# Router products for two tiles at a time, and both norms from one variance

### Which function is being tuned?

```python
def _layernorm(x, axis=-1, eps=1e-05):
    m = jnp.mean(x, axis=axis, keepdims=True)
    v = jnp.var(x, axis=axis, keepdims=True)
    return (x - m) / jnp.sqrt(v + eps)

# _L0_ffn_ref: D = 64, ROUTER_H = 32, E = 6
rh = jax.nn.relu(features @ router_w1 + router_b1)
expert_logits = jax.nn.softmax(rh @ router_w2 + router_b2, axis=-1)
...
# _L1_ffn_ref: EPS_RMS = 1e-06
def _rmsnorm(v, w):
    return v * jax.lax.rsqrt(jnp.mean(v * v, axis=-1, keepdims=True) + EPS_RMS) * w
h = _rmsnorm(x, ln1_w)
...
h = h + _L0_attn_ref(_layernorm(h, axis=-1), ...)
h = h + _L0_ffn_ref(_layernorm(h, axis=-1), ...)
h = h + _L1_attn_ref(_layernorm(h, axis=-1), ...)
h = h + _L1_ffn_ref(_layernorm(h, axis=-1), ...)
```

### Which lines change?

The first router now gathers two tiles: each gives two hidden products of 64 rows by 32 columns, and the four results stand on the partitions 0, 32, 64 and 96 of two banks. The relus handle 64 partitions at once, and one set of four logit products with 24 columns follows for the pair, in place of four with 12 for each tile. The logit bias is no longer a row of ones in the hidden tile; VectorE adds it as it copies the logits out, once for each tile of the pair. In the double norm VectorE copies the centred tile to SBUF, GpSimd squares it, and ScalarE takes both factors from the one variance v: exp(-0.5 ln(v + 1e-5)) and exp(-0.5 ln((1 + 1e-6) v + 1e-11)), the second being the product of both norms. VectorE multiplies the centred tile with each. The loads of the router's weights and biases are laid out anew.

```diff
-b_r1 = sbuf(stack, "b_r1", [D + RH0, 1])
-w_r2 = sbuf(stack, "w_r2", [128, 2 * E0])
+b_r1 = sbuf(stack, "b_r1", [128, 1])
+w_r2 = sbuf(stack, "w_r2", [128, 4 * E0])
+b_r2 = sbuf(stack, "b_r2", [128, E0])
...
-            small.append((w_r2[D * h:D * h + RH0, E0 * h:E0 * h + E0], ap["rw2"]))
-            small.append((w_r2[D * h + RH0:D * h + RH0 + 1, E0 * h:E0 * h + E0], ap["rb2"]))
+            for n in range(2):
+                rows = slice(D * h + RH0 * n, D * h + RH0 * n + RH0)
+                small.append((w_r2[rows, E0 * (2 * n + h):E0 * (2 * n + h) + E0], ap["rw2"]))
+                small.append((b_r1[rows, :], ap["rb1"]))
...
-            (b_r1[0:RH0, :], ap["rb1"]), (b_r1[D:D + RH0, :], ap["rb1"]),
+            (b_r2[:, :], ap["rb2"]),
...
-                        bank_read = s["var_scaled"] if twice is not None else s["logged"]
+                        bank_read = s["rms_logged"] if twice is not None else s["logged"]
                         pe.wait_ge(bank_read.sem, bank_read.at(t - 2))
                         nc.tensor.matmul(bank[SUM[u]][:, 0:wide(t)], table("mean"), sq[:, u, 0:wide(t)],
                                          start=True, stop=True).then_inc(s["summed"].sem, 1)
...
                     if -1 in stages and layer_norm:
-                        pe.wait_ge(s["normed"].sem, s["normed"].at(t + 2 - RING))
+                        bank_read = s["copied"] if twice is not None else s["normed"]
+                        pe.wait_ge(bank_read.sem, bank_read.at(t + 2 - RING))
                         nc.tensor.matmul(bank[(slot + 2) % RING][:, 0:wide(t + 2)], table("center"), src[:, cols(t + 2)],
                                          start=True, stop=True).then_inc(s["centred"].sem, 1)
-                    if 3 in stages and router == 1:
+                    if 3 in stages and group_done(t - 2):
+                        m = (t - 2) // 2
                         pe.wait_ge(s["normed"].sem, s["normed"].at(t - 2))
-                        pe.wait_ge(s["relued"].sem, s["relued"].at(t - 3))
-                        pe.wait_ge(s["odd_relued"].sem, s["odd_relued"].at(t - 3))
-                        for b in range(2):
-                            rows = slice(D * b, D * b + D)
-                            mm = nc.tensor.matmul(bank[HIDDEN[b]][D * b:D * b + RH0, 0:wide(t - 2)], w_r1[rows, :],
-                                                  keep[rows, cols(t - 2)], start=True, stop=True)
+                        pe.wait_ge(s["relued"].sem, s["relued"].at(m - 1))
+                        pe.wait_ge(s["odd_relued"].sem, s["odd_relued"].at(m - 1))
+                        for k in range(t - 1 - 2 * m):
+                            for b in range(2):
+                                rows = slice(D * b, D * b + D)
+                                q0 = D * b + RH0 * k
+                                mm = nc.tensor.matmul(bank[HIDDEN[b]][q0:q0 + RH0, 0:wide(2 * m + k)], w_r1[rows, :],
+                                                      keep[rows, cols(2 * m + k)], start=True, stop=True)
                         mm.then_inc(s["hidden"].sem, 1)
-                    if 4 in stages and router == 1:
-                        pe.wait_ge(s["relued"].sem, s["relued"].at(t - 3))
-                        pe.wait_ge(s["odd_relued"].sem, s["odd_relued"].at(t - 3))
-                        pe.wait_ge(s["logits_out"].sem, s["logits_out"].at(t - 4))
+                    if 4 in stages and group_done(t - 3):
+                        m = (t - 3) // 2
+                        pe.wait_ge(s["relued"].sem, s["relued"].at(m))
+                        pe.wait_ge(s["odd_relued"].sem, s["odd_relued"].at(m))
+                        pe.wait_ge(s["logits_out"].sem, s["logits_out"].at(m - 1))
                         g = wide(t - 3) // 4
                         for n in range(4):
-                            mm = nc.tensor.matmul(scores(1 - u)[0:g, n * 2 * E:(n + 1) * 2 * E],
-                                                  rh[:, 1 - u, n * g:n * g + g], w_r2[:, :], start=True, stop=True)
+                            mm = nc.tensor.matmul(scores(0)[0:g, n * 4 * E:(n + 1) * 4 * E],
+                                                  rh[:, m % 2, n * g:n * g + g], w_r2[:, :], start=True, stop=True)
                         mm.then_inc(s["scored"].sem, 1)
...
-                    if 0 in stages:
+                    if 0 in stages and twice is None:
...
+                    if 1 in stages and twice is not None:
+                        act.wait_ge(s["rms_scaled"].sem, s["rms_scaled"].at(t - 2))
+                        nc.scalar.activation(lg2[:, u, 0:wide(t)], bank[SUM[u]][:, 0:wide(t)], ACT.Ln, bias=both_eps,
+                                             scale=1.0 + RMS_EPS).then_inc(s["rms_logged"].sem, 1)
                     if 1 in stages:
                         act.wait_ge(s["logged"].sem, s["logged"].at(t))
-                        rstd_read = s["mean_square"] if twice is not None else s["normed"]
-                        act.wait_ge(rstd_read.sem, rstd_read.at(t - 2))
+                        act.wait_ge(s["normed"].sem, s["normed"].at(t - 2))
                         nc.scalar.activation(rstd[:, u, 0:wide(t)], lg[:, u, 0:wide(t)], ACT.Exp, scale=-0.5).then_inc(s["scaled"].sem, 1)
-                    if 2 in stages and twice is not None:
-                        act.wait_ge(s["mean_square"].sem, s["mean_square"].at(t - 1))
-                        act.wait_ge(s["rms_scaled"].sem, s["rms_scaled"].at(t - 3))
-                        nc.scalar.activation(lg2[:, 1 - u, 0:wide(t - 1)], ms[:, 1 - u, 0:wide(t - 1)], ACT.Ln, bias=rms_eps).then_inc(s["rms_logged"].sem, 1)
-                        act.wait_ge(s["rms_logged"].sem, s["rms_logged"].at(t - 1))
-                        act.wait_ge(s["rms_normed"].sem, s["rms_normed"].at(t - 3))
-                        nc.scalar.activation(rms[:, 1 - u, 0:wide(t - 1)], lg2[:, 1 - u, 0:wide(t - 1)], ACT.Exp, scale=-0.5).then_inc(s["rms_scaled"].sem, 1)
-                    if 3 in stages and router == 1:
-                        act.wait_ge(s["hidden"].sem, s["hidden"].at(t - 2))
-                        act.wait_ge(s["scored"].sem, s["scored"].at(t - 4))
-                        nc.scalar.activation(rh[D:D + RH0, u, 0:wide(t - 2)], bank[HIDDEN[1]][D:D + RH0, 0:wide(t - 2)], ACT.Relu,
-                                             bias=b_r1[D:D + RH0, :]).then_inc(s["odd_relued"].sem, 1)
+                    if 1 in stages and twice is not None:
+                        act.wait_ge(s["rms_logged"].sem, s["rms_logged"].at(t))
+                        act.wait_ge(s["rms_normed"].sem, s["rms_normed"].at(t - 2))
+                        nc.scalar.activation(rms[:, u, 0:wide(t)], lg2[:, u, 0:wide(t)], ACT.Exp, scale=-0.5).then_inc(s["rms_scaled"].sem, 1)
+                    if 3 in stages and group_done(t - 2):
+                        m, h = (t - 2) // 2, RH0 * (t - 1 - (t - 2) // 2 * 2)
+                        act.wait_ge(s["hidden"].sem, s["hidden"].at(m))
+                        act.wait_ge(s["scored"].sem, s["scored"].at(m - 2))
+                        nc.scalar.activation(rh[D:D + h, m % 2, 0:wide(t - 2)], bank[HIDDEN[1]][D:D + h, 0:wide(t - 2)], ACT.Relu,
+                                             bias=b_r1[D:D + h, :]).then_inc(s["odd_relued"].sem, 1)
                 straight(NT, body, LAST, first=-1, unroll=UNROLL)
...
             def _(pool):
...
                     nc.gpsimd.memset(rh[:, :, :], 0.0).then_inc(ones_set, 1)
-                    pool.wait_ge(ones_set, 1)
-                    for at in (RH0, D + RH0):
-                        nc.gpsimd.memset(rh[at:at + 1, :, :], 1.0).then_inc(ones_set, 1)
-
-                if router == 1:
-                    pool.wait_ge(ones_set, 3)
                 if router:
                     nc.gpsimd.memset(logits[:, :, :], 0.0).then_inc(logits_clear, 1)
+
+                def body(t, slot, stages):
+                    u = slot % 2
+                    if 0 in stages:
+                        pool.wait_ge(s["copied"].sem, s["copied"].at(t + 1))
+                        pool.wait_ge(s["summed"].sem, s["summed"].at(t - 1))
+                        got = cent[:, (slot + 1) % 4, 0:wide(t + 1)]
+                        nc.gpsimd.tensor_tensor(sq[:, 1 - u, 0:wide(t + 1)], got, got, ALU.mult).then_inc(s["squared"].sem, 1)
+                if twice is not None:
+                    straight(NT, body, LAST, first=-1, unroll=UNROLL)
...
+                    if LAST in stages and group_done(t + 1 - LAST):
+                        r = t + 1 - LAST
+                        m = r // 2
+                        dve.wait_ge(s["scored"].sem, s["scored"].at(m))
+                        g = wide(r) // 4
+                        for k in range(r + 1 - 2 * m):
+                            at = 8 * (2 * m + k)
+                            dst = logits[0:g, at:at + 8, :].rearrange("p (b j) e -> p j b e", b=2)
```

(65 more changed lines are left out.)

### What did one profiled run look like?

The page is one execution under the profiler, slowest core; times in us unless marked ns, Lnnn a source line. Parts: engine busy times, 40 slices in busy tenths (PEclk is TensorE's granted clock), DMA queues, the critical chain, the costliest instruction groups (busy, mean ns, idle before and its releaser), DMA issues. The chain is left out here.

```text
span 2473.4 us, 52117 instructions
## 1 busy us (share of the span) xinstructions
PE 2182.3 (88%) x21354; PEld 1134.7 (46%) x21354; DVE 1750.5 (71%) x2174; ACT 1264.0 (51%) x2369; POOL 196.2 (8%) x228
## 2 busy tenths in 40 slices
PE   4799999999988699988866999997859999999999
PEld 2366666666643222236633666664523333333333
DVE  0377777777744466649976888885477777777777
ACT  1655555555545344463375888886423333333332
POOL 0021111111110000001101111110000000000000
PEclk8799999999999799999997999998579999999999
DMA  8000000000000000000000000000100000000000
GB/s 265 1 2 2 2 2 2 2 2 2 2 1 1 1 1 1 1 0 3 3 1 1 2 2 2 2 2 2 38 3 9 9 5 9 9 9 9 9 5 13
DMA packets 9919, 26.93 MB, mean 11 GB/s; under 512 B 4564, under 2 KB 7636, under 8 KB 8660
## 3 DMA queue, kind: packets, MB, share of 16 engines
q1 hardware_dynamic: 5328, 16.46, 1.9%
q10 hardware_dynamic: 4356, 7.14, 1.1%
HBM read 18.81 MB, written 4.78 MB: 10 GB/s over the span
## 5 line engine op out<-in xcount | busy, mean ns | idle before, releaser
L1256 ACT ACTIVATE e_silu<-banks 128x984 f32<-128x984 f32 (+3 forms) x209 | 207.1, 991 | 429.4 <-PE banks L1194 427.5
L1283 DVE TENSOR_TENSOR e_prod<-banks,e_silu 128x984 f32<-128x984 f32 (+3 forms) x209 | 247.0, 1182 | 141.1 <-ACT e_silu L1256 132.4
L827 DVE TENSOR_TENSOR a_sc<-banks,const 128x1168 f32<-128x1168 f32 x128 | 175.4, 1370 | 150.2 <-PE banks L674 150.2
L1287 DVE TENSOR_TENSOR e_hg<-banks,e_prod 128x984 f32<-128x984 f32 (+3 forms) x209 | 246.9, 1181 | 7.2
L1194 PE MATMUL banks<-normed,e_w 64*128 64x492 f32 (+2 forms) x836 | 228.8, 624 | 0.0
L1219 PE MATMUL banks<-e_hg,e_w 128*64 128x492 f32 (+2 forms) x836 | 218.3, 601 | 0.7 <-DVE e_hg L1287 0.7
L1199 PE MATMUL banks<-normed,e_w 64*128 64x492 f32 (+2 forms) x836 | 208.0, 574 | 0.3 <-DVE e_prod L1283 0.3
L1656 ACT ACTIVATE s_pr<-s_pr,s_mx 128x128 f32<-128x128 f32 x512 | 156.6, 392 | 18.4 <-DVE s_mx L1717 18.4
L687 PE MATMUL banks<-a_sc,a_xt 128*64 128x292 f32 x1024 | 154.9, 423 | 0.8 <-ACT a_gs L768 0.8
L751 ACT ACTIVATE a_relu<-banks 128x584 f32<-128x584 f32 x128 | 84.1, 657 | 108.0 <-PE banks L643 105.1
L445 PE MATMUL banks<-n_sq,const 128*128 128x492 f32 (+1 forms) x190 | 115.8, 697 | 22.0 <-ACT n_sq L495 21.7
(11 more groups left out here) (234 smaller groups left out, 4084.4 us busy)
## 6 DMA issues: line engine op xcount, KB each, us to landing
image<-in_x SPq DMA_DIRECT2D x4, 2048.0 KB, 16.9
out_h<-resid SPq DMA_DIRECT2D x18, 246.0 KB, 2.0
resid<-in_txt ACTq DMA_DIRECT2D x1, 4096.0 KB, 18.8
e_w<-in_w SPq DMA_DIRECT2D x4, 340.0 KB, 5.6
w_tok<-in_wtok SPq DMA_DIRECT2D x2, 400.0 KB, 5.1
spare<-in_const ACTq DMA_DIRECT2D x1, 713.0 KB
c_raw_pick<-in_const SPq DMA_DIRECT2D x1, 704.0 KB, 8.0
const<-in_const ACTq DMA_DIRECT2D x1, 701.0 KB
```

The source lines that it names most:

```text
L827: nc.vector.tensor_tensor(sc[:, ring, :, :], psum[:, SCB:SCB + 4, 0:W], table("causal")[:, 0:W].unsqueeze(1).broadcast_to([128, 4, W]), AL ...
L1256: nc.scalar.activation(silu[0:n, :, 0:w], psum[0:n, AB:AB + 2, 0:w], ACT.Silu).then_inc(s["silu"].sem, 1)
L1283: nc.vector.tensor_tensor(prod[0:n, :, 0:w], psum[0:n, BB:BB + 2, 0:w], silu[0:n, :, 0:w], ALU.mult).then_inc(s["product"].sem, 1)
L1287: nc.vector.tensor_tensor(hg[0:n, at % RING, :, 0:w], psum[0:n, SPB:SPB + 2, 0:w], prod[0:n, :, 0:w], ALU.mult).then_inc(s["gated"].sem, 1)
```

### What were the times without the change?

| What | Value |
|---|---|
| Time, median of 3 runs | 2477.25 us (2476.35 to 2480.32) |
| The profiled execution: its time, its span | 2475.18 us, 2473.4 us |
| TensorE (PE), busy in the span | 2182.3 us (88%) |
| VectorE (DVE) | 1750.5 us (71%) |
| ScalarE (ACT) | 1264.0 us (51%) |
| GpSimd (POOL) | 196.2 us (8%) |
| n2, 722 to 794 us: PE, DVE, ACT busy; granted clock | 69.9, 28.5, 47.2 us of 72; 0.97 |
| n4, 1258 to 1314 us: PE, DVE, ACT busy; granted clock | 32.7, 47.3, 53.0 us of 56; 0.94 |
| GpSimd's product of two tiles of 128x584 (L812) | 1429 ns |

### What did the forecast say?

The prediction took TensorE to pace the first-router norm pass and ScalarE to be nearly full in the double norm. Router pass -18 us, double norm -11 us and loads +1.5 us summed to -28 us: 2449 us, between 2441 and 2462.

### What happened to the run time?

Run time went down by 1.1%.

The changed kernel took 2448.11 us (median of 4 runs, 2443.07 to 2452.01) against 2476.8 us for the kernel before (median of 4 runs, 2471.0 to 2480.32), a ratio of 0.9889 with a 95% interval of 0.9866 to 0.9912: 28.7 us less.

A forecast was written before the change was run, and what follows sets the result against it.

The forecast's parts named there:

- The router pass would lose 18 us: First-router norm pass: hidden and logit products issued once for two tiles, plus two memsets gone, together -18 us.
- 16 by a period from 3.66 to near 2.8 us: First-router norm pass: TensorE's period per tile falls from 3.66 to near 2.8 us, about 16 us in 19 tiles.
- 1.9 by two memsets: First-router norm pass: two memsets of 1.9 us ahead of the first product go.
- four 64x32 products, two and two on the same rows, run at once: First-router hidden products: if the four overlap, twice the columns at 0.21 ns cost what one tile costs now, 0.95 us.
- The double norm would lose 11 us: Double norm: 0.6 us off each of 19 tiles, -11 us.
- a period of 2.3 us set by ScalarE: Double norm: ScalarE's four operations, 2.2 us, give 2.3 us a tile with jitter, against 2.91 us before.
- VectorE's three operations cost about 2.0 us: Double norm: VectorE falls from four operations to three, about 2.0 us a tile.
- GpSimd's square, taken at 1.2 us, is hidden behind the buffers: Double norm: GpSimd takes the square, about 1.2 us for 492 columns, hidden behind buffers of four.
- the 2.2 us that the prediction had for its four operations: Double norm: ScalarE's four operations at about 0.55 us each give 2.2 us a tile.
- The loads would cost 1.5 us: Ahead of the first norm: three more small loads before the text load, 0.55 us an issue, cost +1.5 us.
- Sum -28 us: Whole kernel: router pass, double norm and loads together give -28 us, 2449 us.
- Slower, because the products on the same rows run one after another and GpSimd and VectorE slow each other to over 3.6 us a tile: Router pass and double norm: neither gains, while loads cost 3 us; about 2485 us, chance of slower 0.02.

### Why was the prediction right, and where its terms were off?

The main cause of the measured outcome is that TensorE, which paces the first router's norm pass, has one set of hidden products and one set of logit products for two tiles instead of one each. The pass fell from 78.2 to 60.5 us and TensorE's busy time in it from 73.0 to 55.8 us. Issuing just these products twice, all else left as changed, took 15.2 of the 17.7 us back, and at full clock 1.52 of the 1.83 us that a pair of tiles had lost (7.32, 5.49 and 7.01 us a pair before, after and with the products doubled). A further 1.9 us are two memsets that no longer stand ahead of the first product. The second part of the outcome is the double norm, 8.5 us shorter; put alone into the kernel before, it took the pass from 64.0 to 55.7 us.

- *The router pass would lose 18 us: 16 by a period from 3.66 to near 2.8 us, 1.9 by two memsets.* It held, in size too, though the size owes something to chance: two traces with the old pass have 78.2 and 80.7 us, three with the new one 60.5, 62.2 and 62.2 us, by the granted clock at the ends of the pass. The period came to 2.75 us, and the first product started 0.97 us after the pass began, 2.90 us before. The step that could have failed was that four 64x32 products, two and two on the same rows, run at once. Their eight passes of 492 columns took 0.96 us; four took 0.95 us before.
- *The double norm would lose 11 us, by a period of 2.3 us set by ScalarE.* It lost 8.5 us at 2.55 us a tile. What failed is the step that VectorE's three operations cost about 2.0 us and that GpSimd's square, taken at 1.2 us, is hidden behind the buffers. They cost 2.55 us with the waits inside them. A product of two SBUF operands grew from 0.66 to 1.47 us beside the square, and VectorE became the pace, without a gap; in the same pass the same product took 0.66 us once the squares were over. With the two products reading the centred tile from PSUM, same operations and same shapes, the product took 0.66 us, the square fell from 1.36 to 1.00 us, the period to 2.13 us and the pass from 55.5 to 48.7 us. ScalarE then sets the pace, near the 2.2 us that the prediction had for its four operations. So the change gave away 6.8 us by the place of one operand. The Trainium skill has this as a rule in "SBUF — State Buffer", section "SBUF: two separate sides": a GpSimd operation that reads SBUF and a VectorE operation with two SBUF inputs share a port pair by an exclusive lock, and whoever comes second blocks. The traces agree: the product of 1.47 us ends 0.53 us after the square, and the first product, which starts 0.16 us ahead of the square, keeps its 0.65 us. By that rule the prediction would have had VectorE's product wait for the rest of the square.
- *The loads would cost 1.5 us.* This term was too small: the first norm began 3.0 us later in the changed kernel, and 3.9 to 5.3 us later in three other kernels with the same loads, while the kernel with the old loads stood at 61.7 us. Three issues of about half a microsecond were counted; what they do to the queue was not. ScalarE's queue of loads, before and then after the change, up to the text load (`resid<-in_txt`):

```profile
41.20 0.61 ACTq L322 DMA_DIRECT2D resid<-in_txt  x1
```
```profile
41.09 0.92 ACTq L324 DMA_DIRECT2D b_r<-in_rb  x1
...
43.02 0.61 ACTq L326 DMA_DIRECT2D resid<-in_txt  x1
```

The text load is issued 1.8 us later and takes 20.0 us in place of 18.8. In three other kernels with these loads it was issued between 44.46 and 46.03. Which of the queue's stalls grows is not shown; no kernel changed the loads alone.

- *Sum -28 us.* Measured were -28.7 us between medians, within 1 us of the forecast. So close a match is luck: the terms alone do not give it. Traced, the terms give -17.7 - 8.5 + 3.0 = -23.2 us, less than forecast, and unchanged stretches gave another 8.9 us in the profiled pair. The largest, 6.2 us, is the last norm pass, where the granted clock was 0.62 after and 0.53 before. It is not tied to the change in the runs: the pass took 64.5 us before and 58.3, 65.0, 62.0, 65.0 and 67.1 us in the five kernels with all or part of the change, and the one with the router part alone had 65.0 us, near the kernel before. The interval of the ratio, 22 to 33 us when multiplied out on 2476.8 us, holds 23.2 us. So about 23 us is the worth of the change as this pair of traces shows it, with the start of the first norm (3.0 us later here, up to 5.3 us in others) and the router pass on their better side. Whether the remaining 5 us of the medians is chance alone stays open.
- *Slower, because the products on the same rows run one after another and GpSimd and VectorE slow each other to over 3.6 us a tile.* The products did not run one after another. GpSimd and VectorE did slow each other, to 2.55 us a tile and not 3.6.

### What carries over to other kernels?

Where TensorE paces a stage and its products use a part of the array, gather two tiles and fill the other columns: here four products of 64 rows by 32 columns cost what two cost (0.96 and 0.95 us), and a set of logit products took no longer with 24 columns for two tiles than with 12 for one (0.78 and 0.88 us to the next product). Before work is moved to GpSimd, look at what VectorE reads in the same stretch: leave one of its two operands in PSUM, which brought 6.8 us here. Keeping the products out of GpSimd's time may do as well; that was not tried. And when a forecast meets the measured total, still cut both traces into stages. Here two terms were too good for the change, and unchanged code made up the difference.

### What did the runs show of the hardware?

The interference of GpSimd and VectorE goes both ways in this kernel. VectorE's product of two SBUF tiles of 128x492 took 1.47 us beside the square and 0.66 us without a conflict (before the change, and in the changed pass after the last square), and the square took 1.36 us beside such products and 1.00 us beside products with a PSUM operand. The order of their starts decides who is slowed: a product that started 0.19 us after a square took 1.34 us and the square 1.00 us, a product that started 0.16 us ahead of the square took 0.65 us and the square 1.36 us. In the profile the time lost stands inside the slowed operation, not as idle time before it. VectorE's copy from PSUM to SBUF took 0.66 us in both.

The same last norm pass, with the same 190 products, took between 58.3 and 67.1 us in six traces, with granted clocks from 0.62 down to 0.50. TensorE was busy for over 90% of the pass each time. What sets the clock there is not shown. That spread of 9 us in one stage of 60 us is as large as the range of the changed kernel's four runs (8.9 us), and a change worth less than that is better read from its own stage than from the total.
